# Clearing a stage's semaphores by ranges instead of one by one

## The diff under test

At the exit of a stage the numbers of its semaphores are sorted and joined into ranges of neighbours, and SyncE gets one clear for each range. Before, it got one for each semaphore. The function is `Phase.__exit__`; nothing else differs.

```diff
     def __exit__(self, *a):
         out = self.ctx.__exit__(*a)
-        for sem in self.used:
-            self.nc.sync.sem_clear(sem)
+        runs = []
+        for n in sorted(sem.num for sem in self.used):
+            if runs and runs[-1].stop == n:
+                runs[-1] = range(runs[-1].start, n + 1)
+            else:
+                runs.append(range(n, n + 1))
+        for run in runs:
+            self.nc.sync.sem_clear(run)
         return out
```

## What the kernel has to compute

```python
x = x + attn_a(layernorm(x), Wq, Wkv, Wout, bout, rel_emb)
x = x + ffn(layernorm(x), router_w, w1, b1, w2, b2)
x = x + attn_b(layernorm(x), qkv_w, qkv_b, ..., decay_logits)
x = x + ffn(layernorm(x), router_w, w1, b1, w2, b2)

# ffn: each token goes to its best expert, up to C = T / E tokens each
h = relu(einsum('gecd,edf->gecf', expert_inputs, w1) + b1)
expert_outputs = einsum('gecf,efd->gecd', h, w2) + b2
out = einsum('gecd,gtec->gtd', expert_outputs, combine)
```

## The kernel as it stood

| | before |
|---|---|
| median of 3 runs | 1106.92 us |
| lowest and highest | 1104.48 and 1108.74 us |
| the profiled execution's own time | 1098.76 us |
| its span in the trace | 1096.9 us |
| mean granted TensorE clock | 0.928 of full speed |
| PE busy | 964.5 us (88%) |
| DVE busy | 758.0 us (69%) |
| ACT busy | 593.1 us (54%) |
| POOL busy | 330.1 us (30%) |

### One profiled run, no edit

The page is one execution under the profiler, slowest core; times in us unless marked ns, Lnnn a source line. Parts: engine busy times, 40 slices in busy tenths (PEclk is TensorE's granted clock), DMA queues, the critical chain, the costliest instruction groups (busy, mean ns, idle before and its releaser), DMA issues. The chain is left out here.

```text
span 1096.9 us, 18648 instructions
## 1 busy us (share of the span) xinstructions
PE 964.5 (88%) x6220; PEld 627.4 (57%) x6220; DVE 758.0 (69%) x2263; ACT 593.1 (54%) x1165; POOL 330.1 (30%) x417
## 2 busy tenths in 40 slices
PE   6889999999999999999739388889999999997474
PEld 4666666767766767677439355344444444444463
DVE  6766758777676767677533599887888888872523
ACT  4866757666676756567413183415555555555121
POOL 2522112211221111112053207343544344521523
PEclk9999999999999999999859698968999999999587
DMA  6540000000000000000161100000000000000623
GB/s 194 120 126 2 1 1 1 1 1 1 1 1 2 1 1 2 1 2 1 51 184 43 53 0 1 1 1 1 1 2 1 1 2 1 1 1 1 208 59 101
DMA packets 49546, 32.16 MB, mean 29 GB/s; under 512 B 9339, under 2 KB 46124, under 8 KB 49452
## 3 DMA queue, kind: packets, MB, share of 16 engines
q1 hardware_dynamic: 47404, 26.72, 8.6%
q0 software_dynamic: 2048, 4.26, 1.2%
HBM read 21.38 MB, written 11.69 MB: 30 GB/s over the span
## 5 line engine op out<-in xcount | busy, mean ns | idle before, releaser
L562 ACT ACTIVATE attn_a_prob<-attn_a_score,attn_a_m_all 128x128 f32<-128x128 f32 (+7 forms) x256 | 188.9, 741 | 50.8 <-DVE attn_a_m_all L482 46.9
L912 ACT ACTIVATE attn_b_probT<-attn_b_st 128x1024 f32<-128x1024 f32 (+1 forms) x192 | 145.2, 808 | 130.2 <-PE attn_b_st L778 128.8
L478 DVE TENSOR_REDUCE attn_a_m_far<-attn_a_score 128x1 f32<-128x512 f32 (+3 forms) x192 | 105.7, 551 | 78.4 <-PE attn_a_score L390 76.3
L402 PE MATMUL attn_a_slot<-tab,attn_a_prob 128*128 128x128 f32 x1152 | 148.8, 273 | 1.4 <-ACT attn_a_prob L562 1.2
L402 PEld LDWEIGHTS attn_a_slot<-tab,attn_a_prob 128*128 128x128 f32 x1152 | 131.7, 140 | 9.8 <-issue 2.1
L414 PE MATMUL attn_a_o<-attn_a_ptsa,Vd 128*64 128x512 f32 x288 | 136.4, 603 | 0.0
L414 PE MATMUL attn_a_o<-attn_a_ptsb,Vd 128*64 128x512 f32 x288 | 136.4, 603 | 0.0
L841 DVE CUSTOM_DVE_ANT_0 attn_b_slot<-attn_b_slot,later 128x128 f32<-128x128 f32 (+3 forms) x256 | 118.6, 522 | 18.5 <-PE attn_b_slot L753 18.5
L571 ACT ACTIVATE attn_a_ptsa<-attn_a_slot 128x512 f32<-128x512 f32 x144 | 85.9, 597 | 80.5 <-PE attn_a_slot L402 79.8
L753 PE MATMUL attn_b_slot<-KS,attn_b_alone 128*128 128x512 f32 (+2 forms) x384 | 125.3, 423 | 2.9 <-POOL attn_b_alone L934 2.5
L482 DVE CUSTOM_DVE_ANT_0 attn_a_score<-attn_a_score,bias_near,attn_a_m_far 128x256 f32<-128x256 f32 (+2 forms) x192 | 107.4, 559 | 6.8
(11 more groups left out here) (244 smaller groups left out, 1838.3 us busy)
## 6 DMA issues: line engine op xcount, KB each, us to landing
moe_weights_w<-in_L_ffn_w_dram SPq DMA_DIRECT2D x32, 256.0 KB, 5.0
to_experts<-xn SPq DMA_DIRECT2D x2, 1056.0 KB, 11.4
moe_experts_xe<-to_experts SPq DMA_DIRECT2D x16, 132.0 KB, 2.5
bias_by_query_and_key<-bias_by_distance SPq DMA_DIRECT2D x2, 1024.0 KB
bias_near<-bias_by_query_and_key SPq DMA_DIRECT2D x2, 1024.0 KB, 6.2
from_experts<-xn SPq DMA_DIRECT2D x2, 1024.0 KB, 11.4
moe_experts_back<-from_experts SPq DMA_DIRECT2D x8, 256.0 KB, 3.9
X<-in_L_attn_a_x_dram SPq DMA_DIRECT2D x2, 512.0 KB, 4.8
```

The costliest lines, as they stand in the source:

```text
L402: ins = nc.tensor.transpose(dst[:, jj * P:(jj + 1) * P], probs(g)[:, 2 * jj + half, i * P:(i + 1) * P], ident[:, :])
L478: nc.vector.tensor_reduce(least, score[t % 2][:, at:at + nk - win], AX.X, ALU.min).then_inc(far_done, 1)
L562: nc.scalar.activation(probs(g)[:, j, 0:nk], score[t % 2][:, at:at + nk], ACT.Exp, bias=m_all[:, j:j + 1], scale=-1.0, accum_out=rowsum[g ...
L912: nc.scalar.activation(probT[n % 2][:, two, lo:], st[:, two, lo:], ACT.Exp, scale=-1.0).then_inc(exp_done, 1)
```

## Expected

TensorE is busy in nearly every slice of the attention stages; the change shortens only SyncE's work between stages. Dispatch ends 1.3 us plus program end 0.3 give 1.6: 1106.92 - 1.6 = 1105.3 us, range 1102.0 to 1109.0.

## Measured

New time over old: 0.9973, so close to no change.

| | before | after |
|---|---|---|
| median | 1106.66 us (18 runs) | 1103.76 us (18 runs) |
| lowest to highest | 1103.70 to 1110.69 us | 1102.91 to 1104.93 us |
| ratio, 95% interval | | 0.9973 (0.9964 to 0.9983) |
| profiled execution, its span | 1098.76, 1096.9 us | 1104.56, 1102.9 us |
| clears of semaphores | 195 | 15 |

One slow run of before at 1320.59 us is left out of the range, and so is one at 1253.53 us (granted clock 0.72) among the 26 runs of before that the experiments are set against. The change makes the kernel 0.27% faster: 3.0 us, by the interval 1.9 to 4.0.

The account below looks back on a forecast made before the run.

Parts of the forecast that it names:

- The dispatch's end: After each of two dispatches, 12 clears precede the expert-input loads TensorE waits for; ranges save 0.65 us each, 1.3 in all.
- The end of the program: 31 of the last 32 clears run during the output's store; without them its landing is the wait: 0.3 us (0 to 0.5).
- The other clears: After opening, first attention, geometry, second attention: SyncE next issues loads needed much later or waits for TensorE; gain nothing.
- The rival of a dearer range: Ranges cost twice 0.06 us per semaphore: dispatch ends grow 0.7 us each, the end up to 1.8; 1110.1 us; no separate chance.

## Review

### Why the prediction was right, and where it missed

**The main cause.** The gain comes from the clears that stood right ahead of a load or of the program's end: 12 at each of the two dispatches and 31 at the end. With ranges in those stages alone the kernel took 1103.67 us against 1106.10, ratio 0.9975 (0.9965 to 0.9985); the whole change has 0.9973. With ranges in all the other stages, 131 clears fewer, the ratio was 1.0006 (0.9996 to 1.0016). With every one of the clears in these stages done ten times the kernel took 31.3 us longer (two runs), where the trace counts 30.6 us of added clears: one for one.

**The dispatch's end** was predicted at 0.65 us each, since SyncE issues the loads of the expert inputs behind its clears and TensorE waits for these. That was right: from the engines' meeting to the load 0.74 us became 0.13, 0.61 us each, and TensorE's first transposes came 0.60 us sooner behind the first dispatch and 0.52 us behind the second.

**The end of the program** was predicted at 0.3 us: a gain until the output's store becomes the wait. The mechanism was right and the size half of what it was. The prediction set the landing anywhere in 2.3 to 2.9 us after the last store's issue. That was the spread over four stores; the one that counts is the last, and it cannot have taken more than the 2.7 us from its issue to the end of the span after the change. The 31 clears also lasted a little longer than was worked out, to 1096.4 us and not 1096.2. After the change the span ends 2.4 us after the end of the last store's issue, against 3.0 before: 0.6 us. SyncE, which had not waited for the stores before, then waits 1.3 us for them.

**The other clears** were given nothing, because the loads behind them were said to be needed much later. For the opening this reason was false. With the opening cleared four times over, 4.8 us more of clears there cost 4.1 us of time (2.7 to 5.5): POOL's wait for the attention's output bias rose from 0.7 to 5.7 us, and TensorE's for POOL from 0.5 to 5.5 us. A wait for that load stood in the trace of before, 0.7 us long, and was overlooked. The forecast of nothing for the change itself still held, with a ratio of 1.0006 for ranges in the other stages alone, but not for the reason given, so that was luck. Why the earlier load gained nothing is open. In the kernel with ranges in the other stages alone it took 6.8 us to land instead of 4.9, while the DMA engines were 97% busy, and POOL waited 1.2 us for it. In the trace of the whole change it took 4.9 us and POOL did not wait, but TensorE's granted clock was 0.50 between 30 and 35 us, where it was 1.00 before, and the first attention lasted 2.2 us longer.

**The rival of a dearer range** (twice the cost per semaphore) fell: a range of 12 takes 45 ns in the trace, less than two single clears of 28 ns.

**The size.** The prediction summed to 1.6 us, the traces to 1.8, and the median fell by 2.9. The interval of the ratio reaches down to 1.9 us, and that of the kernel with ranges in the predicted places alone to 1.7, so 1.8 us may be nearly all there is. Whether about 1 us more is real, and where it arises, was not tested and stays open. If real, it comes from the three places too, since the rest gave at most 0.4 us. One place where it could arise is the experts' stage, which begins with TensorE's clock at 0.50 (1.2 GHz) and in which the clock comes up 3.3 to 6.5 us after the first transposes. From the first clear ahead of it to its last addition to the activations `X` that stage took 46.8 to 48.1 us (mean 47.3) in four cases behind a range, and 47.7 to 49.1 us (mean 48.4) in six behind single clears. That is 1.1 us and not 0.61, but the cases of one kind lie as far apart as that, and at the second dispatch it was 48.0 us before and 48.1 after the change. So it is not shown.

### What to carry to other kernels

Instructions of a queue that only keeps the books cost what stands behind them: look for the next load, store or meeting in the same queue and for who waits for that, and count the others as nothing. Whether a load is "needed much later" is read from the list of waits of its consumer, in the stretch where it is used, and not from the order of the source. When one profiled execution is far from the timed median, compare short distances inside the traces, not their spans, and look at what the granted clock did in between.

### What the runs showed of the hardware that was not expected

A clear over a range costs far less than the clears that it replaces: 28 ns for one semaphore, 45 ns for 12, 78 ns for 25, while each single clear with its gap takes about 58 ns of SyncE's time.

TensorE's granted clock in the first attention differs from one execution to the next. Between 30 and 35 us it was 1.00 in before and 0.50 (1.2 instead of 2.4 GHz) after, though the work is the same. The windows of before, then of after (busy us of PE, PEld, DVE, ACT and POOL, then the clock, the DMA share and GB/s):

```profile
30.00:35.00 5.00, 4.12 (x33) 3.77 (x33) 2.97 (x13) 3.73 (x12) 3.62 (x4) 1.00 0.60 126
```

```profile
30.00:35.00 5.00, 4.38 (x21) 4.41 (x21) 2.17 (x8) 1.80 (x7) 3.44 (x3) 0.50 0.31 55
```

With ranges in every stage but the two dispatches and the program's end it was 0.66 in the same window, and 1.00 with ranges in those alone. So it was down there in the two traces whose opening is cleared by a range, and not in those of the four other kernels. That is one trace of each, so no cause can be told from them, but it moves a span by as much as the change does: from the opening's first clear to the first one behind the first attention it took 518.0 and 518.6 us in those two, and 516.4 to 516.5 in the three kernels in which the opening is cleared once, one by one.

The experts' stage differs in the same way. The windows from 4.51 us after the engines' meeting at the second dispatch's end, of before, then of after:

```profile
1050.00:1055.00 5.00, 5.00 (x19) 4.15 (x19) 0.98 (x3) 1.83 (x5) 0.00 (x0) 0.73 0.32 84
```

```profile
1056.44:1061.44 5.00, 5.00 (x16) 3.99 (x16) 0.88 (x2) 1.60 (x4) 0.00 (x0) 0.64 0.25 63
```

After the change the loads and the transposes came sooner, but the clock came up later, and the trace has 16 matmul rows in this window instead of 19.

The dispatch stage, too, comes in two lengths. Its 16 writes of tokens, first to last start, in the first dispatch of before, of after, and of the kernel with the opening cleared four times:

```profile
L245 POOL DMA_INDIRECT to_experts<-xn,slot x16: 954/958/1236, 549.2 to 568.4; - x16
```

```profile
L251 POOL DMA_INDIRECT to_experts<-xn,slot x16: 954/958/1236, 551.7 to 573.3; - x16
```

```profile
L246 POOL DMA_INDIRECT to_experts<-xn,slot x16: 957/962/1237, 554.1 to 575.7; - x16
```

19.2 us in before, 21.6 in the others, also where nothing of the dispatch was changed. After, POOL waits 2.7 us in the midst for a slot that VectorE computes late. The profiled execution of before is the one of six that lacks this hold, in both dispatches, which makes 4.9 us of its short span. What causes the hold was not tried.
